# Six loads of the far features moved from behind a step's fifth product to the beginning of the step

**Profiler page.** One profiled execution on the slowest core, in us unless ns is written; L12 is line 12 of the kernel. 1 busy time (PEld: TensorE's weight loads), 2 busy tenths in 40 slices (PEclk: granted clock), 3 DMA queues, 4 the chain that ended last, 5 costly groups with the idle time before them and its releaser, 6 DMA issues.

```text
span 2595.5 us, 33918 instructions
## 1 busy us (share of the span) xinstructions
PE 2144.6 (83%) x7256; PEld 1427.7 (55%) x7256; DVE 1962.3 (76%) x1818; ACT 1516.7 (58%) x2146; POOL 1931.6 (74%) x1036
## 2 busy tenths in 40 slices
PE   0588888889889889889879889889889889888889
PEld 0355555556556556556556556556556556555555
DVE  2478778778778778778778778778778778877877
ACT  0366556556556556556556556556556556656655
POOL 6478778778778778778778778778778777766763
PEclk9799899898898899899899889899889899889889
DMA  3455555555655655655555555555656556555551
GB/s 90 115 149 140 141 144 140 150 136 139 151 134 142 151 135 143 151 132 144 150 131 145 149 131 146 148 130 149 145 131 157 137 138 152 133 138 146 137 135 36
DMA packets 244528, 356.20 MB, mean 137 GB/s; under 512 B 46575, under 2 KB 79727, under 8 KB 244370
## 3 DMA queue, kind: packets, MB, share of 16 engines
q1 hardware_dynamic: 236306, 347.52, 52.8%
q0 software_dynamic: 8192, 8.40, 1.8%
HBM read 338.96 MB, written 16.78 MB: 137 GB/s over the span
## 4 chain that ended last, share of the span: by engine, by line
issue 25%; DVE 21%; DMA 19%; SPq 15%; PE 11%; POOL 7%; DVEq 2%; ACT 1%; ACTq 0%; POOLq 0%
DMA feat<-features_by_row 15%; SPq L252 8%; SPq L244 7%; POOL low L306 5%; DVE full_ps L540 5%; DVE low L547 4%; DVE full L537 4%; DVE acc L562 3%; DMA far_x<-features_by_row 3%; PE out L688 3%; DVE prod L522 3%; PE out L679 2%; PE out L664 2%; PE out L681 2%; POOL emb L310 1%
## 5 line engine op out<-in xcount | busy, mean ns | idle before, releaser
L306 POOL TENSOR_TENSOR low<-full,high 128x1024 fp32r<-128x1024 f32 x640 | 1522.6, 2391 | 68.6 <-ACT high L411 60.0
L688 PE MATMUL out<-low,w_high 128*128 128x512 f32 x1792 | 626.9, 432 | 362.1 <-POOL low L306 362.1
L411 ACT ACTIVATE high<-full 128x1024 fp32r<-128x1024 f32 x640 | 674.8, 1054 | 327.0 <-DVE full L537 321.2
L679 PE MATMUL out<-high,w_high 128*128 128x512 f32 x1792 | 789.6, 441 | 4.1 <-ACT high L411 4.1
L537 DVE TENSOR_TENSOR full<-hid,feat 128x1024 f32<-128x1024 f32 x640 | 766.9, 1214 | 4.4 <-ACT hid L425 0.5
L522 DVE TENSOR_TENSOR prod<-base,feat 128x1024 f32<-128x1024 f32 x256 | 311.2, 1216 | 584.3 <-DMA feat<-features_by_row 533.5
L681 PE MATMUL out<-high,w_low 128*128 128x512 f32 x1792 | 738.8, 412 | 0.0
L688 PEld LDWEIGHTS out<-low,w_high 128*128 128x128 f32 x1792 | 345.6, 197 | 540.3 <-POOL low L306 416.4
L664 PE MATMUL out<-prod,w_sb 128*128 128x512 f32 x1024 | 534.9, 649 | 16.2 <-DVE prod L522 16.2
L318 POOL TENSOR_TENSOR far<-far_x 96x512 f32<-96x512 f32 x64 | 80.5, 1258 | 511.0 <-issue 454.4
L679 PEld LDWEIGHTS out<-high,w_high 128*128 128x128 f32 x1792 | 355.3, 198 | 117.6 <-issue 22.3
(11 more groups left out here) (79 smaller groups left out, 853.6 us busy)
## 6 DMA issues: line engine op xcount, KB each, us to landing
feat<-features_by_row SPq DMA_DIRECT2D x2304, 128.0 KB, 3.3
far_x<-features_by_row SPq DMA_DIRECT2D x384, 64.0 KB
features_by_row<-turned_x SPq DMA_DIRECT2D x256, 64.0 KB, 3.0
emb<-in_tbl_dram,ids_now POOLq DMA_INDIRECT x224, 3.9
full<-in_w_dram SPq DMA_DIRECT2D x1, 1024.0 KB, 8.2
emb<-in_tbl_dram,ids_sb POOLq DMA_INDIRECT x32, 2.4
emb<-in_wt_dram SPq DMA_DIRECT2D x1, 512.0 KB, 5.6
w_sb<-in_w_fwd_dram SPq DMA_DIRECT2D x1, 256.0 KB
```

The costliest lines, as they stand in the source:

```text
L306: nc.gpsimd.tensor_tensor(low[:, j, :, :], full[:, BY_POOL.index(i), :, :], high[:, j, :, :].bitcast(fp32), op=ALU.subtract).then_inc(low_ ...
L411: nc.scalar.activation(high[:, j, :, :], src, ACT.Copy).then_inc(high_ready, 1)
L679: nc.tensor.matmul(out1[par][:, :], w1_high[:, j, half, :], high[:, j, half, :], start=(i == 0 and half == 0), stop=False)
L688: mm = nc.tensor.matmul(out1[par][:, :], w1_high[:, j, half, :], low[:, j, half, :], start=False, stop=last and half == 1)
```

**Timings so far.**

| what | before |
|---|---|
| median of 3 runs | 2600.66 us |
| the profiled execution, its own time | 2597.36 us |
| its span | 2595.5 us |
| mean granted TensorE clock, share of full speed | 0.915 |
| busy: PE / VectorE / GpSimd / ScalarE | 2144.6 / 1962.3 / 1931.6 / 1516.7 us |
| VectorE's idle time before the first layer's products, put down to a feature load | 533.5 us |
| GpSimd's idle time before the far product | 511.0 us |
| from one group of far loads to the next, mid-run (1186.41 to 1225.37 us) | 38.96 us |
| bytes moved on average | 137 GB/s |

**Reference program.**

```python
def _cin_layer(h, x0, W, b):
    z = jnp.einsum('bhd,bmd->bhmd', h, x0).reshape(bsz, H * M, d)
    return jax.nn.relu(jnp.einsum('bcd,oc->bod', z, W) + b[None, :, None])
out0 = _cin_layer(inputs, inputs, W0, b0)            # inputs: 1024 x 32 x 64, out0: 128 channels
next_hidden, direct0 = out0[:, :64, :], out0[:, 64:, :]
direct1 = _cin_layer(next_hidden, inputs, W1, b1)
z = jnp.sum(jnp.concatenate([direct0, direct1], axis=1), axis=-1)
h = jnp.concatenate([z, dense_ctx], axis=1)
h = jnp.maximum(h @ W_top1 + b_top1, 0.0)
h = jnp.maximum(h @ W_top2 + b_top2, 0.0)
y = h @ W_top3
```

**Modification.** The call of the six far loads moves from behind the loads of part 1, which follow VectorE's product 4 (the fifth), to behind the load of the base tile (part 0), ahead of the wait for product 4. At step 0 a wait for the first far product is added.

```diff
                 wait(sp, x_stored, 32 * min(t + 4, T) if known(t) else 32 * (t + 4))
                 load_features((s + 2) % 4, 0)
+                if s % 2 == 0:
+                    if known(t) and t == 0:
+                        sp.wait_ge(far_made, 2)
+                    load_far((s + 2) % 4)
                 wait_product(sp, t, 4)
                 load_features((s + 2) % 4, 1)
-                if s % 2 == 0:
-                    load_far((s + 2) % 4)
                 wait_product(sp, t, 5)
                 load_features((s + 2) % 4, 2)
```

**Forecast.** The prediction took latency through two loaded DMA engines to bound the stop, with PE limiting the gain: a period of 33.3 us instead of 38.96, 64 times 5.65, 360 us less, so 2240 us, range 2140 to 2380.

**After the run.** Run time went down by 11.1%.

The changed kernel takes 2311.51 us, the median of 4 runs (2308.6 to 2314.55), against 2600.26 us before, a ratio of 0.889 (95% interval 0.8875 to 0.8905). That is 288.8 us less, or 4.5 us in each of the 64 periods of two steps.

A forecast was written before the change was run, and what follows sets the result against it.

The forecast's parts named there:

- Two loaded engines bound the stop: VectorE's 8.69 us wait for part 2: far loads put about 196 KB on each of two DMA engines; latency, not total bandwidth, bounds.
- SyncE's issue order: On SyncE's queue: far loads' 3.88 us of issue fit its idle time, starting 6.8 us earlier; part 2 issues 3.9 us earlier.
- The wait that remains moves to part 1: Before part 1, wanted at 1192.2 us: 0.5 to 3.5 us of waiting remains instead of 8.7; part 2 follows 2 us behind.
- the prediction's 1.5 us for the start: On the two engines: SyncE is free from 1179.54 us, and they move the far rows from about 1181 us on.
- the stop chosen as the example: VectorE idle 8.69 us, from 1194.51 to 1203.20 us, until part 2 lands; once in every two steps.
- TensorE holds the gain back: PE's busy time is 33.5 us a period, about 31 at full clock; it limits the gain, so a 33.3 us period is taken.
- 5 to 8 us of gain: Gain in each period of 38.96 us from the shorter VectorE wait, before PE holds it back.
- The way to a slower kernel: Far rows now ahead of part 1: with the odd step's backlog, the stop grows about 1 us, 2660 us; slower chance 0.04.

The follow-up runs named there:

- the spread one: Far loads' source dimensions reordered to outermost 16 (sixteen engines, not two), old place, against the kernel before: 2091.45 us against 2592.49, ratio 0.8065.

**Why the prediction was right, and which term was mis-sized.**

The forecast was 2240 us within 2140 to 2380, faster with a chance of 0.93; measured were 2311.51 us.

**The main cause.** The six far loads, with an outermost dimension of 2, run on two of sixteen DMA engines, and every load issued behind them waits for its share on those two. Reordering their dimensions to an outermost 16, with the old place, issue and bytes, took the kernel from 2592.5 to 2091.5 us and cut VectorE's waits for feature loads from 533.5 to 5.1 us. The change leaves the loads on their two engines and issues them 6.9 us earlier; the far product (GpSimd's product of the far rows) came 7.0 us earlier in its step, and VectorE's waits for feature loads fell from 533.5 to 241.1 us, which is the whole gain of 289 us.

**Two loaded engines bound the stop: right.** The prediction read this from stretches in which it took the DMA engines to be 11% busy, at 33 to 45 GB/s. The digit shown there only says 10 to 19%; the trace gives 13 to 15%, which fits two of sixteen better. It also holds for the last 4 us of the stop only; before that all engines were busy, at 216 GB/s. With the dimensions reordered the kernel moved 84 more packets a period, 14 for each far load: the number to be expected if each engine that takes part adds one packet of its own. With the far loads spread, moving them made no difference (2091.45 against 2091.71 us).

**SyncE's issue order: not the cause.** The prediction also counted that part 2, the feature loads right behind the far ones, is issued 3.9 us earlier. With the far loads spread and left in the old place, part 2 was still issued 3.9 us behind the first of them, and the stop was gone. What matters is what lies ahead on the two engines.

**The wait that remains moves to part 1: right in place, short in size.** The prediction gave 0.5 to 3.5 us (its own terms, 228 KB at 16 to 20 GB/s from 1181 us against 1192.2 us, give 0.2 to 3.1) and took a period of 33.3 us, which left some 3 us. Measured were 3.7 us in the period looked at and 3.95 us in the mean (241.1 us in 61 waits). Part 2 came in time, as predicted. The mis-sized term is the time in which two engines move the far rows and their share of part 1: 13 to 16 us from the first issue by the prediction, 16.4 us in the trace (1256.18 to 1272.59). Less the prediction's 1.5 us for the start, that is 15.3 GB/s for one engine and not 16 to 20. The prediction had read its rate from stretches in which only two engines work. In the changed kernel (the period that begins at 1222 us) all sixteen were busy for 9.9 us of the way, at 230 GB/s, which is 14.4 GB/s each if shared evenly (an estimate); in the 3.9 us with two engines at work it was up to 26 GB/s each. So the other loads did slow the two engines, though they did not set the stop.

The gain of a period was 4.5 us instead of 5.65. Of the missing 1.1 us, 0.9 is this longer wait (3.95 and not 3.0 us). The rest is that the stop chosen as the example, 8.69 us, is longer than the mean of 8.47 us (533.5 us in 63 waits).

**TensorE holds the gain back: wrong for this kernel.** The prediction took its period of 33.3 us from PE's busy time at the slowed clock, with a floor of 31 us at full clock. TensorE did not bind the changed kernel: it was 2% of the chain that ended last, and DMA 35%. That 33.3 us came near the measured 34.2 us (the mean from one group of far loads to the next) is partly luck, since this term chose the point within 5 to 8 us of gain, and it was the DMA wait that decided. The floor itself is real, and was met when the far loads were spread: the period was 30.8 us, with TensorE busy for 96% of the span.

**The way to a slower kernel** was that the stop would move to part 1 and grow. It did move, but the far rows were through 7.0 us sooner, more than the 2.2 us by which part 1 is wanted sooner, so the stop became shorter by 5.0 us.

**What to carry to other kernels.**

The stretch in which the DMA engines were 13 to 15% busy while VectorE, TensorE and GpSimd waited was not idle DMA here: it was two engines of sixteen with a queue. Where a trace shows such a stretch, look at the outermost dimension of what was issued before it; reordering the dimensions gave 501 us here, moving the loads 289 us. If such a load has to stay, issue it as early as its buffer allows, ahead of an idle stretch of the queue. Count also how much sooner the load behind it is wanted; with a third of the far loads on two engines, issuing that third first and not last was worth 167 us.

**What the runs showed of the hardware.**

What one DMA engine moved, in rows of 2 KB, depended on the others. With two at work the core moved 40 GB/s (before, 1199.6 to 1203.2 us) to 53 GB/s (changed, 1224.8 to 1228.7 us) in all, so at most 20 to 26 GB/s each; with all sixteen busy it was 230 GB/s (1228.7 to 1238.6 us), an estimated 14.4 GB/s each. Over both kinds of stretch, the far product began 14.6 us after the first far issue before and 14.5 us after it in the changed kernel, for 196 KB an engine. A load's first bytes moved about 1 us after its issue (issued at 1184.65 us; DMA share 0.14 from 1185.15 to 1185.65 us, 0.79 in the next half microsecond).

The mean granted TensorE clock rose with each stop removed, 0.915, 0.979 and 0.996 for the kernel before, the changed and the spread one, and PE's busy time for the same matmuls fell from 2144.6 to 2075.1 and 2004.2 us. In the stop looked at, PE stood idle from 1199.1 to 1204.6 us; its granted clock was 1.00 up to 1201.5 us, 0.50 (the level of 1.2 GHz) from 1202 to 1207 us, and 1.00 again from 1209 us, after it had been at work from 1204.6 us on. In the changed kernel PE was idle in the stop for 1.8 us (1272.0 to 1273.8 us), and the clock stayed at 1.00.

The time of issue does not show on how many engines a load runs: the six far loads took SyncE 3.88 us on two engines and 3.77 us on sixteen. What shows it is the load behind: feature loads land in 3.3 us in the median, but part 2 landed 12.8 us after its issue (1190.42 to 1203.20).
